# Attention run batch by batch with the projections as tasks, queries and keys spread to 64-row strips through DRAM, mask added on TensorE

**Trace summary.** The page is one execution under the profiler, slowest core; times in us unless marked ns, Lnnn a source line. Parts: engine busy times, 40 slices in busy tenths (PEclk is TensorE's granted clock), DMA queues, the critical chain, the costliest instruction groups (busy, mean ns, idle before and its releaser), DMA issues.

```text
span 428.3 us, 8587 instructions
## 1 busy us (share of the span) xinstructions
PE 375.1 (88%) x2808; PEld 323.1 (75%) x2808; DVE 304.5 (71%) x865; ACT 236.0 (55%) x516; POOL 110.8 (26%) x124
## 2 busy tenths in 40 slices
PE   4597888998888679999989998999999999999950
PEld 4484655665566468788868888999999999999950
DVE  4958568757777697727794267788888888888830
ACT  1345468757678363355413346666666666666720
POOL 5321251000000002000026606143434343433332
PEclk9999789989899989999989999999999999999995
DMA  8410620560000196298216234442423232323262
GB/s 238 192 51 1 171 79 2 169 227 2 0 2 2 16 385 252 59 428 334 99 32 253 101 41 84 79 62 49 65 49 70 49 66 44 73 41 73 33 148 25
DMA packets 21993, 44.39 MB, mean 104 GB/s; under 512 B 5340, under 2 KB 17884, under 8 KB 20672
## 3 DMA queue, kind: packets, MB, share of 16 engines
q1 hardware_dynamic: 14720, 32.22, 21.8%
q0 software_dynamic: 6832, 11.33, 14.2%
q10 hardware_dynamic: 416, 0.53, 0.3%
HBM read 33.48 MB, written 11.63 MB: 105 GB/s over the span
## 4 chain that ended last, share of the span: by engine, by line
PE 63%; DVE 20%; issue 6%; ACT 6%; POOL 1%; DMA 1%; ACTq 1%; DVEq 0%; POOLq 0%
PE ps L630 54%; DVE p_sb L1293 4%; PE ps L799 3%; PE ps L813 2%; DVE w_lo L1608 2%; ACT w_hi L1190 2%; DVE p_t L1303 2%; DMA wmod_first<-in_wmod 1%; ACT q_sub L1049 1%; DVE act_lo L1554 1%; DVE act_f L1540 1%; PE ps L922 1%; PE ps L786 1%; POOL acc L556 1%; DVE w_lo L1532 1%
## 5 line engine op out<-in xcount | busy, mean ns | idle before, releaser
L1608 DVE TENSOR_TENSOR w_lo<-w_raw,w_hi 128x768 fp32r<-128x768 f32 x72 | 69.0, 958 | 10.8 <-ACT w_hi L1190 8.1
L556 POOL DMA_INDIRECT acc<-y_out,of_slot x23 | 36.7, 1595 | 92.9 <-DVE y_out L1621 90.5
L1190 ACT ACTIVATE w_hi<-w_raw 128x768 fp32r x72 | 60.3, 837 | 0.0
L1058 ACT ACTIVATE p_sb<-p_sb,nmax 128x256 f32<-128x256 f32 (+1 forms) x128 | 47.5, 443 | 6.4 <-DVE nmax L1299 6.2
L1188 ACT ACTIVATE r_f<-ps 128x256 f32<-128x256 f32 (+1 forms) x75 | 25.1, 334 | 46.9 <-PE ps L630 44.7
L630 PE MATMUL ps<-xt_hi,w_hi 128*128 128x256 f32 x160 | 47.6, 297 | 1.6 <-DVE xt_lo L1520 0.9
L630 PE MATMUL ps<-xt_hi,w_lo 128*128 128x256 f32 x160 | 45.2, 283 | 0.0
L630 PE MATMUL ps<-xt_lo,w_hi 128*128 128x256 f32 x160 | 45.2, 282 | 0.0
L799 PE MATMUL ps<-ident,p_sb 128*128 128x128 f32 x192 | 29.5, 294 | 14.3 <-DVE p_t L1303 12.2
L1293 DVE CUSTOM_DVE_ANT_0 p_sb<-ps,mask 128x256 f32<-128x256 f32 (+1 forms) x128 | 37.9, 352 | 2.2 <-PE ps L786 0.9
L630 PE MATMUL ps<-xt_lo_odd,w_hi 128*128 128x128 f32 x140 | 38.6, 275 | 0.0
(11 more groups left out here) (246 smaller groups left out, 1010.5 us busy)
## 6 DMA issues: line engine op xcount, KB each, us to landing
w_raw<-in_experts SPq DMA_DIRECT2D x8, 1920.0 KB, 11.8
w_raw<-in_shared SPq DMA_DIRECT2D x2, 1920.0 KB, 9.3
slots_x<-zeros SPq DMA_DIRECT2D x8, 260.0 KB, 3.1
xg<-slots_x SPq DMA_DIRECT2D x8, 256.0 KB, 2.9
x_all<-in_x SPq DMA_DIRECT2D x4, 256.0 KB, 4.4
wmod_rest<-in_wmod SPq DMA_DIRECT2D x1, 1024.0 KB, 8.0
acc<-x_all SPq DMA_DIRECT2D x4, 256.0 KB, 12.2
acc<-y_shared POOLq DMA_DIRECT2D x1, 1024.0 KB
```

Source lines behind the costliest of these rows:

```text
L556: pool.indirect_dma_start(acc[:, :], bass.IndirectOffsetOnAxis(ap=of_slot[:, block, AT_TOKEN - C:AT_TOKEN - C + 1].bitcast(i32), axis=0), ...
L1058: last = act.activation(w, w, ACT.Exp, scale=SCALE, bias=nmax[:, u % SR, 2 * qt + i:2 * qt + i + 1])
L1190: act.activation(w_hi[:, tile, :], next_weights(2, eid, tile), ACT.Copy).then_inc(s_wh, 1)
L1608: dve.tensor_tensor(w_lo[:, tile, :], next_weights(2, eid, tile), w_hi[:, tile, :].bitcast(fp32), ALU.subtract).then_inc(s_wlo, 1)
```

**Old kernel.**

| what | before |
|---|---|
| time, median of 3 runs | 434.9 us (428.3 to 437.19) |
| the profiled execution's own time | 430.11 us |
| its span | 428.3 us |
| PE busy (TensorE matmul) | 375.1 us (88%) |
| DVE busy (VectorE) | 304.5 us (71%) |
| ACT busy (ScalarE) | 236.0 us (55%) |
| PE, share of the chain that ended last | 63% |
| DVE, share of that chain | 20% |
| HBM read, written | 33.48 MB, 11.63 MB |

**Task.**

```
mod = silu(c) @ wmod                              # sa, ca, ga, sb, cb, gb; |ga|, |gb| >= 0.25
h = layernorm(x) * (1 + ca) + sa                  # x: 4 x 256 x 256
q, k, v = (h @ W.T + bias, 16 heads of 16)
scores = where(mask, -1e9, q k^T / 4); out = softmax(scores) v
x = x + ga * (out @ Wo.T + bo)
h = layernorm(x) * (1 + cb) + sb
x = x + gb * (top-2 of 8 experts(h) + 2 shared experts(h))
```

**Change tried.** The attention runs batch by batch: eight units of two heads for each batch, all 32 written out without a loop. The projections of the next batch's queries, keys and values, the remaining first layernorms, the output projection and the second layernorm's transposes of the batch before are tasks, one behind a unit at fixed places. Queries and keys are projected once for 256 columns, without the repetition; their high and low parts are stored to DRAM and loaded back into 64-row strips (queries: high, high, low, low; keys: high, low, high, low), so that one matmul makes a score's four products. The mask is written into the scores' bank by a matmul with the identity; VectorE then only reduces to the maximum, and ScalarE takes the exponentials from PSUM. The scale of the scores is put into the key's weights. Before the first unit only two batches are normalised and only one is projected. The shared expert's weights are split in the last seven units. One batch's output projection is left for the shared experts' stage.

```diff
@@ SyncE
+            def spill(qk, b, m):
+                sp.wait_ge(s_clo, 4 * b + 2 * qk + m + 1)
+                dram = (q_dram, k_dram)[qk][b, m]
+                for at, part in enumerate((c_hi[qk], c_lo[qk], c_hi[qk])[0:2 + qk]):
+                    sp.dma_start(dram[:, at, :, :], part[:, m, :].bitcast(fp32)).then_inc(s_spill[2 * b + m], 16)
+
+            def strips(b, m):
+                half = 2 * b + m
+                sp.wait_ge(s_spill[half], 16 * 5)
+                if half >= HR:
+                    sp.wait_ge(s_s, QP * (half - HR + 1))
+                for i in range(2):
+                    for part in range(2):
+                        at = slice(2 * STR * i + STR * part, 2 * STR * i + STR * part + STR)
+                        sp.dma_start(st[0][at, half % HR, :, :],
+                                     q_dram[b, m].rearrange("(a i) u d n -> i (u d) a n", i=2)[i]).then_inc(s_strip[half], 16)
+                        sp.dma_start(st[1][at, half % HR, :, :],
+                                     k_dram[b, m].rearrange("(a i) u d n -> i (u d) a n", i=2)[i, D * part:D * part + STR]
+                                     ).then_inc(s_strip[half], 16)
...
-            sp.dma_start(wqk_raw[:, 0, :], wqk[:, 0, :]).then_inc(s_wqkl[0], 16)
+            sp.dma_start(wqk_raw[:, :, :], wqk).then_inc(s_wqkl, 16)
...
+            for b in range(B):
+                for qk in range(2):
+                    for m in range(2):
+                        spill(qk, b, m)
+                for m in range(2):
+                    strips(b, m)
...
@@ TensorE
+        TASKS = {U: (kind, U // NP + step) for U in range(UNITS)
+                 for slot, kind, step, first, end in ((0, "q", 1, 0, B - 1), (1, "k", 1, 0, B - 1), (2, "ln", 2, 0, 1),
+                                                      (2, "oc", -1, 1, B), (3, "v", 1, 0, B - 1), (4, "ln", 3, 0, 1),
+                                                      (4, "po", -1, 1, B), (7, "ch", -1, 1, B))
+                 if U % NP == slot and first <= U // NP < end}
...
-                tok = slice(ch * TC, (ch + 1) * TC)
-                pairs = []
-                for k in range(KC):
-                    w = slice((m * KC + k) * P, (m * KC + k + 1) * P)
-                    pairs += three(wqk_hi[:, w], wqk_lo[:, w], h_hi[:, k, tok], h_lo[:, k, tok])
-                products(pe, ps[:, bank, :], pairs).then_inc(done, 1)
...
+            def project(qk, b):
+                pe.wait_ge(s_hlo, b + 1)
+                tok = slice(b * N, (b + 1) * N)
+                for m in range(2):
+                    pairs = []
+                    for k in range(KC):
+                        heads = slice(m * P, (m + 1) * P)
+                        pairs += three(wc_hi[:, qk, k, heads], wc_lo[:, qk, k, heads],
+                                       h_hi[:, k, tok], h_lo[:, k, tok])
+                    last = products(pe, ps[:, QK_BANK(qk, b), m * N:(m + 1) * N], pairs)
+                last.then_inc(s_proj, 1)
...
+            def scores(U):
+                b, p = divmod(U, NP)
+                half, a = divmod(U, QP)
+                if a == 0:
+                    pe.wait_ge(s_strip[half], 16 * 8)
+                if U >= 2:
+                    pe.wait_ge(s_exp, U - 1)
+                for i in range(2):
+                    pe.matmul(ps[:, 2 * (U % 2) + i, 0:3 * P], ident_r[:, :], mask_r[:, :], start=True, stop=False, skip_group_check=True)
                 for qt in range(TB):
                     keys = (qt + 1) * P
-                    for part in range(2):
-                        for r in (2 * pair, 2 * pair + 1):
-                            strip = slice(STR * r, STR * r + STR)
-                            last = pe.matmul(ps[:, r, QK[qt]:QK[qt] + keys],
-                                             q_st[strip, b * N + qt * P:b * N + (qt + 1) * P],
-                                             k_parts[strip, part, b * N:b * N + keys],
-                                             start=part == 0, stop=part == 1, skip_group_check=True)
+                    for i in range(2):
+                        strip = slice(2 * STR * i, 2 * STR * i + 2 * STR)
+                        last = pe.matmul(ps[:, 2 * (U % 2) + i, QK[qt]:QK[qt] + keys],
+                                         st[0][strip, half % HR, a, qt * P:(qt + 1) * P].bitcast(f32r),
+                                         st[1][strip, half % HR, a, 0:keys].bitcast(f32r),
+                                         start=False, stop=True, skip_group_check=True)
                 last.then_inc(s_s, 1)
...
+            for U in range(UNITS):
+                if U + 3 < UNITS:
+                    scores(U + 3)
+                if U % 2 == 0 and U > 0:
+                    values_back(U // 2 - 1)
+                if U + 1 < UNITS:
+                    transposes(U + 1)
+                if U % 2:
+                    values(U // 2)
+                if U in TASKS:
+                    task(*TASKS[U])
...
@@ ScalarE, the exponentials
-                        w = p_sb[:, u % SR, o:o + (qt + 1) * P]
-                        last = act.activation(w, w, ACT.Exp, scale=SCALE,
-                                              bias=nmax[:, u % SR, 2 * qt + i:2 * qt + i + 1])
+                        last = act.activation(p_sb[:, U % SR, o:o + (qt + 1) * P],
+                                              ps[:, 2 * (U % 2) + i, QK[qt]:QK[qt] + (qt + 1) * P], ACT.Exp,
+                                              bias=nmax[:, U % MR, 2 * qt + i:2 * qt + i + 1])
...
@@ VectorE, the maximum
-                    for i in range(2):
-                        j = 2 * qt + i
-                        last = dve.tensor_tensor_reduce(p_sb[:, u % SR, QB[qt] + i * w:QB[qt] + (i + 1) * w],
-                                                        ps[:, 2 * pair + i, QK[qt]:QK[qt] + w],
-                                                        mask[:, qt * P:qt * P + w], 1.0, FLOOR, ALU.add, ALU.max,
-                                                        rmax[:, u % SR, j:j + 1])
-                last.then_inc(s_ttr, 1)
-                dve.wait_ge(s_ttr, g * UN + u + 1)
-                dve.tensor_scalar(nmax[:, u % SR, :], rmax[:, u % SR, :], -SCALE, None, ALU.mult).then_inc(s_nm, 1)
+                    last = dve.tensor_reduce(nmax[:, U % MR, 2 * qt:2 * qt + 2],
+                                             ps[:, 2 * (U % 2):2 * (U % 2) + 2, QK[qt]:QK[qt] + (qt + 1) * P], AX.X, ALU.max,
+                                             negate=True)
+                last.then_inc(s_nm, 1)
```

More of the change, by code:

```diff
@@ L153, in adaln_block_kernel @@
[L153 to L174, removed]
+        SR, TR, HR, MR = 2, 3, 3, 4
@@ L227, in adaln_block_kernel @@
         s_wvl = sem("s_wvl")
-        s_wqkl = [sem(f"s_wqkl{j}") for j in range(2)]
+        s_wqkl = sem("s_wqkl")
         s_wol = sem("s_wol")
@@ L250, in adaln_block_kernel @@
         s_wqks = sem("s_wqks")
[L251 to L256, removed]
+        s_wqkf = sem("s_wqkf")
+        s_bk = sem("s_bk")
+        s_proj = sem("s_proj")
+        s_chi = sem("s_chi")
+        s_clo = sem("s_clo")
+        s_spill = [sem(f"s_spill{j}") for j in range(HALVES)]
+        s_strip = [sem(f"s_strip{j}") for j in range(HALVES)]
         s_wrs = sem("s_wrs")
@@ L736, in rows_by_batch @@
                     last = products(pe, ps[0:B, 6 + i // 2, (i % 2) * C:(i % 2 + 1) * C],
-                                    [(sc_sb[:, k, :], wmod_sb[1][:, k, cols]) for k in range(KC)])
+                                    [(sc_sb[:, k, :], wmod_rest[:, k, cols]) for k in range(KC)])
                 last.then_inc(s_modp, 1)
@@ L821, in values_back @@
                 last.then_inc(s_otr, 1)
-            def group(g, last=False):
-                for u in range(UN):
-                    over, ahead = divmod(u + 3, UN)
-                    if not (last and over):
-                        scores(g + over, ahead)
-                    if u % 2 == 0 and g * UN + u > 0:
-                        values_back(*divmod((g * UN + u) // 2 - 1, B))
-                    over, ahead = divmod(u + 1, UN)
-                    if not (last and over):
-                        transposes(g + over, ahead)
-                    if u in OUT_CHANNELS and last:
-                        attention_to_channels(pe, OUT_CHANNELS[u])
-                    if u % 2:
-                        values(g, u // 2)
-                    if u in OUT_PROJECT and last:
-                        project_out(pe, OUT_PROJECT[u])
-                    if u in PROJ_K and not last:
-                        project_k(g + 1, PROJ_K[u], PROJ_BANK)
-                    if u in PROJ_Q and not last:
-                        project_q(g + 1, PROJ_Q[u], PROJ_BANK)
@@ L860, in _, with bank_free @@
-            transposes(0, 0)
-            pe.wait_ge(s_gstep, 3)
-            for g in range(G - 1):
-                group(g)
-            pe.wait_ge(s_wos, 2)
-            group(G - 1, last=True)
```

(166 more changed lines are left out.)

422 lines of the change are left out of this document (174 added, 248 removed).

**Predicted.** Attention was taken as bound by TensorE and its round trip with the engines reading its banks; first shared matmul 150 us instead of 158, 434.9 - 8 - 3 = 424 us, rounded to 423, range 408 to 437 us.

**After the run.** The edit cost 2.4% of the run time.

The changed kernel took 439.6 us (median of 4 executions, 437.4 to 441.5) against 432.5 us of the kernel before: a ratio of 1.024, with a 95% interval of 1.014 to 1.034. Measured again in a later session with 10 executions it took 437.9 us against 433.6 us, a ratio of 1.010 (1.006 to 1.015). The ratios leave out the executions that fell into a slower state, most of them of the kernel before, so they are not quotients of the medians beside them. So it is slower in both measurements, by 2.4% and by 1.0%; whether by more than 2% stays open. They come from four sessions, in which the kernel before took 430.4 to 433.2 us by the same executions as the ratios, so a difference of 2 to 3 us between runs of two sessions can be that of the sessions.

The account below looks back on a forecast made before the run.

Parts of the forecast that it names:

- 1 us: At each later batch's start in the attention: the trip through DRAM may hold its first unit by 1 us.
- its own sum for the start: Start: projections shrink from 12.71 to about 5 us, two dependent DRAM transfers come in; scores near 36 us instead of 31.
- 147 us for the first shared matmul: End of attention: steady units from near 42 us, four batches about 107, VectorE returning 2; 150 us with holding by the trip.
- A batch with its tasks: Attention: eight units 20.9 us plus projections, values, output projection and transposes, about 28.9 us per batch.
- rival of slower units: Attention: exponentials holding the score banks stretch a unit by 0.3 us, 10 us more; slower by over 2% had chance 0.13.
- The saving of 3 us in the shared experts' stage: Shared experts' stage: one late batch instead of two gives about 3 us.
- even: Attention units: added mask matmuls and fewer score matmuls were taken to cancel, no net time.
- The opposite case that the forecast named: Attention: strips about 6 us late in three batches plus slower units, 18 + 10 us, about 450 us; slower by over 2%: 0.13.

**Why the prediction was wrong.**

**The outcome and its cause.** The forecast was 423 us, a gain of 12 us; the change made the kernel slower, by 2.4% in one measurement and by 1.0% in the other (439.6 us, and 437.9 us when measured again). The cause is that a batch's scores wait for queries and keys that are still on their way to DRAM and back. TensorE stood 7.2, 3.0 and 3.9 us at the first scores of batches 1, 2 and 3, and its clock was at 0.69 to 0.76 of full speed on average in the 10 us behind. With that wait alone taken away (the scores of all batches read the first batch's strips, all transfers still made) the kernel took 417.7 us: 20 us came back, and it was 3.7% faster than the kernel before.

**The step that failed.** The forecast let the trip through DRAM hold each later batch's first unit by "1 us", 3 us in all. Measured it was 14.1 us, and the clock behind. The forecast compared the trip with no room. By its own sum for the start the trip was about 12.7 us long (scores 5 us later than before, although the projections ahead of them were to shrink by 7.7 us). The room was to be read from the tasks' places: the keys are projected behind the second unit, and the next batch's first score is issued in the sixth, three units of about 3 us later. Counted from the end of the keys' projection, TensorE came to the first scores of batches 1, 2 and 3 after 9.3, 10.2 and 10.3 us, and the trip took 16.4, 13.3 and 14.1 us. So by estimate the forecast's own trip was already over this room by 2.4 to 3.4 us a batch, and the real one was longer still.

Its length comes from this: one way is not one transfer. 26 transfers for each batch leave one queue, which needs 0.57 us to issue a store and 0.43 us a load, and with many under way a load of 128 KB needs 4 us to land. With nothing but the order of issue changed (the queries' loads ahead of the keys', the second half's key stores behind the first half's loads) the trip from the keys' low part to the first score fell from 11.5 and 12.4 us to 8.5 and 8.6 us in the later two batches, and the kernel took 422.9 us with all of its computation.

**What the sum lacked altogether.** The clock. Where TensorE stands it can also come back slower, so a wait of 3 us can cost more than 3 us. With TensorE kept busy by repeated mask matmuls during the same waits the kernel took 433.4 us, 4.5 us less, or about 2.5 us when each is set against the kernel before of its own session. Together with the 14.1 us of standing that is 17 to 19 us of the 20.2 us that the run without the wait gave back. The cost is not the same every time: two executions of the changed kernel with 14.1 and 14.3 us of standing took 441.5 and 435.3 us, and in the second the clock stayed full behind one of the three waits.

**What came out, and by what.** The start was forecast right by luck: scores near 36 us, measured 35.84. The projections ended 3 us earlier than the forecast had them (at 20.27 us; from 18.29 us on, 5 us long, gives 23.3), and the trip took 15.6 us instead of its 12.7. The clock behind this first wait, 0.52 from 40 to 50 us, was not in the sum at all.

Without holding by the trip the forecast had 147 us for the first shared matmul, and with the wait taken away it came at 145.2 us. Here too misses offset each other. A batch with its tasks was forecast at 28.9 us and repeated at 25.1 and 25.6 us; so the units were cheaper than the time of the old groups, with the waits in it, had said. Against that stand two stretches that the sum had not: the first units ran at 0.50 of the full clock (36.66 to 49.10 us), and in the last 26 us before the first shared matmul VectorE was busy for 24.1 us and makes up most of the chain of waits. The forecast's rival of slower units (0.3 us each through the held score banks, 10 us) fell: the waits for the exponentials were 3.9 us in all.

**Smaller terms.** The saving of 3 us in the shared experts' stage, for one late batch instead of two, is not there: from the first shared matmul to the end it was 270.3 us before and 270.5 us in the run without the wait. That mask matmuls and fewer score matmuls are "even" is nearly so: a unit's eight score matmuls took 0.66 us before, and now two mask matmuls take 0.35 us and four score matmuls 0.43 us. That is 0.12 us more for a unit, by my estimate 4 us for 32 units. With the mask matmuls left out the kernel took 432.0 us, 5.8 us less, although more than 11 us of work had been taken away; TensorE's waits for the strips and for the exponentials grew by 2.6 and 2.4 us.

**The opposite case that the forecast named** was transfers late by 6 us in each of three batches together with slower units, 450 us. The first half is what happened (4.7 us late on average, and the clock), the second is not, and the time lies between.

**What to carry to other kernels.**

When a change sends data through DRAM between two engines' work, count the whole trip before counting what it saves: number of transfers times the queue's issue time, the stores' landing, the loads' issues, the last landing. Then compare it with the time that the program leaves between the producer's task and the first use, in units of the loop; whatever is over is paid once per batch, and can be paid again in the clock. If the trip is too long, look first at the order on the issuing queue: what the next unit needs must not stand behind what is needed four units later.

**What the runs showed of the hardware.**

- The lower clock after a wait cost 2.5 to 4.5 us in three waits of 3 to 7 us, and matmuls without use during the wait bought that back (437.9 to 433.4 us). I had not expected that a wait of 3.0 us, behind a busy stretch at full clock, would be followed by a window at 0.66. In another execution of the same code a wait of 2.8 us at the same place was followed by a window at 1.00.
- A load of 128 KB of the keys landed in 4.0 us (median; 3.6 us in a second execution) when sixteen loads were issued one behind the other, and in 2.6 us when eight were issued and three stores put between them and the next eight; the bytes were the same. The Trainium skill, "DMA: Bandwidth & Descriptors", section "Anatomy of one DMA — SWDGE (gpsimd) path", gives about 2 us as the fixed part of a transfer that GpSimd issues, mostly the confirmation of the last write. The loads here are issued by SyncE, and that part of theirs was not measured; the keys' landed in 2.3 us at the least (with the second half's stores behind) and, in the changed kernel, in 5.5 us at the most, so of this longest landing more than half is over the shortest one.
- Issuing a store of 128 KB kept the queue for 0.57 us and a load for 0.43 us; with 26 in a batch the queue is a stage of the pipeline of its own.
